# Cross-attention: five banks for the turned values, one matmul of 512 columns against both halves of the values, and the scores' low halves made on GpSimd

**Trace summary.** How to read it: one execution, slowest core, us unless ns; L and a number is a source line. 1 busy time by engine, 2 the same in 40 slices (tenths; PEclk the granted TensorE clock), 3 DMA queues, 4 the chain that set the end, 5 groups by cost and what they waited for, 6 DMA issues and landing times.

```text
span 313.9 us, 8036 instructions
## 1 busy us (share of the span) xinstructions
PE 301.6 (96%) x2244; PEld 286.5 (91%) x2244; DVE 226.4 (72%) x561; ACT 247.6 (79%) x1228; POOL 197.3 (63%) x309
## 2 busy tenths in 40 slices
PE   7999979999999989999999899999999899999993
PEld 7999969999999989999999899999999799999993
DVE  3889886686866886696966866878768866666673
ACT  4999797879787887879787679889785877777780
POOL 1667243667777646767775676677675466777754
PEclk9999999999999999999999999999999999999998
DMA  7940001111121101111111101111111111111101
GB/s 211 345 155 3 3 1 33 53 50 51 33 54 48 46 23 52 50 50 50 50 50 50 52 17 52 49 34 50 50 50 52 50 49 43 48 47 34 33 33 36
DMA packets 18755, 17.61 MB, mean 56 GB/s; under 512 B 1840, under 2 KB 18736, under 8 KB 18736
## 3 DMA queue, kind: packets, MB, share of 16 engines
q1 hardware_dynamic: 18736, 17.36, 18.1%
HBM read 13.16 MB, written 4.19 MB: 55 GB/s over the span
## 4 chain that ended last, share of the span: by engine, by line
PE 84%; DVE 6%; ACT 5%; DMA 2%; issue 1%; POOL 0%; SPq 0%; POOLq 0%; DVEq 0%; ACTq 0%
PE o_bank L417 36%; PE s_bank L389 33%; PE t_bank L408 12%; DVE a_all L678 2%; DMA raw_k<-in_L_xattn_W_K_dram 2%; ACT probs L499 1%; DVE vo_room L635 1%; PE t_bank L373 1%; PE t_bank L326 1%; PE s_bank L326 1%; DVE vo_room L752 1%; ACT a_room L492 1%; ACT pair_room L549 1%; ACT pair_room L544 1%; DVE bn_raw L721 1%
## 5 line engine op out<-in xcount | busy, mean ns | idle before, releaser
L499 ACT ACTIVATE probs<-s_bank,neg_max 128x77 f32<-128x77 f32 x512 | 159.4, 375 | 48.4 <-DVE neg_max L702 48.4
L882 POOL TENSOR_TENSOR probs<-probs,inv_sum 128x462 f32<-128x462 f32 (+1 forms) x94 | 88.9, 955 | 81.8 <-DVE inv_sum L707 81.8
L499 ACT ACTIVATION_READ_ACCUMULATOR probs<-s_bank,neg_max 128x1 f32 x512 | 131.2, 257 | 0.0
L389 PE MATMUL s_bank<-a_room,xt 128*128 128x462 f32 (+1 forms) x576 | 122.6, 356 | 0.0
L417 PEld LDWEIGHTS o_bank<-vo_room,pt 128*128 128x128 f32 (+1 forms) x960 | 118.3, 188 | 1.5
L417 PE MATMUL o_bank<-vo_room,pt 128*128 128x256 f32 (+1 forms) x960 | 119.2, 281 | 0.0
L389 PEld LDWEIGHTS s_bank<-a_room,xt 128*128 128x128 f32 x576 | 95.2, 189 | 5.8 <-issue 0.2
L702 DVE TENSOR_REDUCE neg_max<-s_bank 128x6 f32<-128x462 f32 (+1 forms) x96 | 55.6, 579 | 17.2 <-PE s_bank L389 16.7
L635 DVE TENSOR_TENSOR pt<-t_bank,pt 128x512 fp32r<-128x512 f32 (+1 forms) x96 | 51.6, 592 | 0.3 <-ACT pt L507 0.3
L707 DVE RECIPROCAL inv_sum<-exp_sum 128x6 f32<-128x6 f32 (+1 forms) x96 | 17.5, 182 | 44.7 <-ACT probs L499 44.7
L507 ACT ACTIVATE pt<-t_bank 128x512 fp32r<-128x512 f32 (+1 forms) x96 | 44.1, 543 | 1.1 <-PE t_bank L408 1.1
(11 more groups left out here) (89 smaller groups left out, 240.2 us busy)
## 6 DMA issues: line engine op xcount, KB each, us to landing
xt_raw<-in_x_t_dram SPq DMA_DIRECT2D x32, 128.0 KB, 2.0
x_res<-in_x_dram SPq DMA_DIRECT2D x32, 128.0 KB, 2.0
out_dram<-o_tile SPq DMA_DIRECT2D x32, 128.0 KB, 1.7
raw_k<-in_L_xattn_W_K_dram SPq DMA_DIRECT2D x4, 256.0 KB, 4.6
raw_q<-in_W_Q_t_dram SPq DMA_DIRECT2D x4, 256.0 KB, 5.9
raw_v<-in_L_xattn_W_V_dram SPq DMA_DIRECT2D x4, 256.0 KB, 6.4
raw_o<-in_L_xattn_W_O_dram SPq DMA_DIRECT2D x4, 256.0 KB, 6.8
ctx_raw<-in_ctx_t_dram SPq DMA_DIRECT2D x1, 308.0 KB, 3.0
```

What stands on the lines that cost most here:

```text
L389: last = nc.tensor.matmul(s_bank[s][:, 0:hi - lo], xt[par][:, st, c, :], a_rows[:, bass.ds(a_slot(b, mv) * ND + c, 1), lo:hi].rearrange("p ...
L499: last = nc.scalar.activation(probs[par][:, h * LK:(h + 1) * LK], s_bank[s][:, (h - h0) * LK:(h - h0 + 1) * LK], ACT.Exp, bias=neg_max[:, ...
L882: nc.gpsimd.tensor_tensor(view, view, inv_sum[:, par, h0:h1].unsqueeze(2).to_broadcast([P, h1 - h0, LK]), ALU.mult).then_inc(scaled, 1)
```

**Timings so far.**

- time, median of 3 runs: 316.41 us (316.21 to 316.44)
- profiled execution, its own time: 315.77 us, span 313.9 us
- granted TensorE clock, mean: 0.996
- TensorE busy: 301.6 us (96%)
- ScalarE busy: 247.6 us (79%)
- VectorE busy: 226.4 us (72%)
- GpSimd busy: 197.3 us (63%)

**Computes.**

```python
Qh = (Q @ W_Q).reshape(B, Lq, H, D_K).transpose(0, 2, 1, 3)
Kh = (K @ W_K).reshape(B, Lk, H, D_K).transpose(0, 2, 1, 3)
Vh = (V @ W_V).reshape(B, Lk, H, D_V).transpose(0, 2, 1, 3)
scores = jnp.einsum('bhqd,bhkd->bhqk', Qh, Kh) / jnp.sqrt(jnp.float32(D_K))
attn = jax.nn.softmax(scores + mask, axis=-1)
ctx = jnp.einsum('bhqk,bhkd->bhqd', attn, Vh)
x = Q + ctx.transpose(0, 2, 1, 3).reshape(B, Lq, H * D_V) @ W_O
mu = jnp.mean(x, axis=-1, keepdims=True)
var = jnp.mean(jnp.square(x - mu), axis=-1, keepdims=True)
return (x - mu) * jax.lax.rsqrt(var + LN_EPS) * ln_gamma + ln_beta
```

**Patch.**

- The values' halves now lie side by side (`vo_wide`), and a chunk's high half of probabilities meets both in one matmul of 512 columns; the low half meets the high values in one of 256 after all of those. The two halves of `o_bank` are added by VectorE in `residual`, in two additions. Pieces of the last chunk are full (128 keys, the rest zeros).
- The turned values of a batch go through five banks in a row (`t_bank` and `o_bank`), with one wait, for the last residual.
- The low halves of `a` are made on GpSimd, one after every step, and their high halves one at a time on ScalarE.
- At a change of batch VectorE does the last residual before the first values' bank.

```diff
@@ -42,7 +42,7 @@
     NJ = H // 2
     PW = 2 * LK
     NC = -(-HK // P)
-    CW = [min(P, HK - c * P) for c in range(NC)]
+    HKP = NC * P
     KB = B * LK
     T = LQ // P
     HEADS = [(0, 4), (4, 10), (10, 16)]
...
@@ -92,7 +92,8 @@
         vo_room = sb("vo_room", [P, 2 * NC * D], F32R)
         a = a_room[:, :].rearrange("p (w c n) -> p w c n", w=4, c=ND)
         a_rows = a_room[:, :].rearrange("p (w n) -> p w n", n=HK)
-        vo = vo_room[:, :].rearrange("p (s c n) -> p s c n", s=2, c=NC)
+        vo = vo_room[:, :].rearrange("p (c s n) -> p s c n", s=2, c=NC)
+        vo_wide = vo_room[:, :].rearrange("p (c n) -> p c n", c=NC)
         wk = a_room[:, 0:W_PARTS].rearrange("p (s c n) -> p s c n", s=2, c=ND)
         ctx_raw = over("ctx_raw", [P, ND, KB], "a", W_PARTS)
         wv = vo_room[:, 0:W_PARTS].rearrange("p (s c n) -> p s c n", s=2, c=ND)
...
@@ -179,6 +180,7 @@
 
         ring = [s_bank[0], s_bank[1], t_bank[0], t_bank[1], t_bank[2], s_bank[2], o_bank[0], o_bank[1]]
         S_RING = [0, 1, 5]
+        vo_bank = [t_bank[0], t_bank[1], t_bank[2], o_bank[0], o_bank[1]]
 
         def a_rows_of(c, j, e):
 
...
@@ -357,20 +359,20 @@
                     pe.wait_ge(wo_lo, j // 2 + 1)
                 by_head(wo, vh, j, ring_free, w_made)
 
-            def vo_banks(b, banks, first=False):
+            def vo_banks(b, first=False):
 
                 if first:
                     w_stored_wait(NF - 2)
                     w_stored_wait(NF - 1)
-                elif banks[0] == 0:
+                else:
                     pe.wait_ge(pt_lo, NT * T * b)
-                for g in banks:
-                    if g >= NT:
-                        pe.wait_ge(vo_lo, NV * b + g - NT + 1)
+                for g in range(NV):
+                    if g == NT + 1 and not first:
+                        pe.wait_ge(y_added, T * b)
                     for c in (2 * g, 2 * g + 1):
                         for dc in range(ND):
                             at = (c % 2) * D + dc * P
-                            last = nc.tensor.transpose(t_bank[g % NT][0:CW[c], at:at + P], key_chunk(vo_all[:, ND * b + dc, :], c), ident[:])
+                            last = nc.tensor.transpose(vo_bank[g][:, at:at + P], key_chunk(vo_all[:, ND * b + dc, :], c), ident[:])
                     last.then_inc(vo_made, 1)
 
             def scores_bank(n, par, s, b, first=False):
...
@@ -400,22 +402,23 @@
                     else:
                         pe.wait_ge(scaled, NS * n + NEEDS[j] + 1)
                     if after_vo is not None:
-                        pe.wait_ge(vo_lo, after_vo + (4, 5, 3)[j])
+                        pe.wait_ge(vo_lo, after_vo + j + 1)
                     else:
                         pe.wait_ge(pt_lo, NT * (n - 1) + j + 1)
                     for i in range(T_CHUNKS[j]):
                         c = 4 * j + i
-                        last = nc.tensor.transpose(t_bank[j][0:CW[c], i * P:(i + 1) * P], key_chunk(probs[par], c), ident[:])
+                        last = nc.tensor.transpose(t_bank[j][:, i * P:(i + 1) * P], key_chunk(probs[par], c), ident[:])
                     last.then_inc(turned, 1)
 
             def mix(n, par):
 
-                work = [(c, HI, m) for c in range(NC) for m in (HI, LO)] + [(c, LO, HI) for c in range(NC)]
-                for i, (c, s, m) in enumerate(work):
-                    if c % 4 == 0 and m == HI:
-                        pe.wait_ge(pt_hi if s == HI else pt_lo, NT * n + c // 4 + 1)
-                    last = nc.tensor.matmul(o_bank[par][:, 0:D], pt[par][0:CW[c], s, c, :], vo[0:CW[c], m, c, :],
-                                            start=(i == 0), stop=(i == len(work) - 1))
+                for s, done in ((HI, pt_hi), (LO, pt_lo)):
+                    wide = 2 * D if s == HI else D
+                    for c in range(NC):
+                        if c % 4 == 0:
+                            pe.wait_ge(done, NT * n + c // 4 + 1)
+                        last = nc.tensor.matmul(o_bank[par][:, 0:wide], pt[par][:, s, c, :], vo_wide[:, c, 0:wide],
+                                                start=(s == HI and c == 0), stop=(s == LO and c == NC - 1))
                 last.then_inc(mixed, 1)
 
             def step(half, par, b, after_vo=None, with_scores=True):
@@ -424,8 +427,6 @@
                 if with_scores:
                     pe.wait_ge(xt_lo, n + 2)
                     scores_bank(n + 1, 1 - par, 0, b)
-                    if after_vo is not None:
-                        vo_banks(b, range(NT, NV))
                     scores_bank(n + 1, 1 - par, 1, b)
                 turn(n, par, after_vo, very_last=not with_scores)
                 if with_scores:
@@ -440,10 +441,10 @@
                     step(4 * b + i, 1, b)
                     step(4 * b + i + 1, 0, b)
                 if not last:
-                    pe.wait_ge(a_lo, NA * (b + 2) - ND)
+                    pe.wait_ge(a_lo, NA * (b + 1) + ND)
                 step(4 * b + 3, 1, b + 1, with_scores=not last)
                 if not last:
-                    vo_banks(b + 1, range(NT))
+                    vo_banks(b + 1)
 
             for j in range(NJ):
                 fold_queries(j)
...
@@ -525,15 +526,16 @@
                     step(T * b + 2 * i + 1, 1)
                     if not last:
                         a_piece_hi(b + 1, i, 0)
-                        a_piece_hi(b + 1, i, 1)
                     step(T * b + 2 * i + 2, 0)
                     if not last:
-                        a_piece_hi(b + 1, i, 2)
+                        a_piece_hi(b + 1, i, 1)
                 if last:
                     turned_hi(T * b + T - 1, 1)
                     return
                 step(T * b + T - 3, 1)
+                a_piece_hi(b + 1, 0, 2)
                 step(T * b + T - 2, 0)
+                a_piece_hi(b + 1, 1, 2)
                 step(T * b + T - 1, 1)
                 for g in range(1, NV):
                     vo_bank_hi(b + 1, g)
...
@@ -716,13 +719,15 @@
 
                 dve.wait_ge(x_res_in[par], 16 * (half + 1))
                 dve.wait_ge(mixed, n + 1)
-                nc.vector.tensor_tensor(y[par][:], o_bank[par][:, 0:D], x_res[par][:], ALU.add).then_inc(y_added, 1)
+                nc.vector.tensor_tensor(y[par][:], o_bank[par][:, 0:D], x_res[par][:], ALU.add).then_inc(y_first, 1)
+                dve.wait_ge(y_first, n + 1)
+                nc.vector.tensor_tensor(y[par][:], o_bank[par][:, D:2 * D], y[par][:], ALU.add).then_inc(y_added, 1)
                 dve.wait_ge(y_added, n + 1)
                 nc.vector.bn_stats(bn_raw[:, par, :], y[par][:]).then_inc(bn_done, 1)
 
             def statistics(n, par):
 
-                dve.wait_ge(consts, 5)
+                dve.wait_ge(zeroed, 1)
                 dve.wait_ge(bn_done, n + 1)
                 nc.vector.bn_aggr(mean_var[:, par, :], bn_raw[:, par, :]).then_inc(stats_done, 1)
 
...
@@ -794,17 +799,10 @@
                     late()
 
             def batch(b, last):
-                def a_early(c):
-                    a_piece_lo(b + 1, c, 0, 3 * c + 1)
-                    a_piece_lo(b + 1, c, 1, 3 * c + 2)
-
-                def a_late(c):
-                    a_piece_lo(b + 1, c, 2, 3 * c + 3)
-
                 step(4 * b, 0, vo_b=b)
                 with dve.Fori(0, 2) as i:
                     step(4 * b + i, 1)
-                    step(4 * b + i + 1, 0, early=None if last else lambda: a_early(i), late=None if last else lambda: a_late(i))
+                    step(4 * b + i + 1, 0)
                 step(4 * b + 2, 1)
                 if last:
                     n = T * b + T - 1
@@ -816,11 +814,15 @@
                     last_norm(n, 4 * b + 3, 1)
                     return
                 step(4 * b + 3, 0)
-                step(4 * b + 3, 1, mask_b=b + 1, early=lambda: vo_first_bank(b + 1))
-                residual(T * b + T - 1, 4 * b + 3, 1)
+
+                def residual_and_vo():
+                    residual(T * b + T - 1, 4 * b + 3, 1)
+                    vo_first_bank(b + 1)
+
+                step(4 * b + 3, 1, mask_b=b + 1, early=residual_and_vo)
+                vo_bank_lo(b + 1, 1)
+                vo_bank_lo(b + 1, 2)
                 statistics(T * b + T - 1, 1)
-                for g in range(1, NT):
-                    vo_bank_lo(b + 1, g)
 
             def a_stores(j):
                 for c in range(ND):
@@ -847,12 +849,12 @@
             max_bank(0, 0, 0, b=0)
             max_bank(0, 0, 1, b=0)
             max_bank(0, 0, 2, b=0)
+            invert_bank(0, 0, 0)
             vo_first_bank(0)
-            invert_bank(0, 0, 0)
+            invert_bank(0, 0, 1)
+            invert_bank(0, 0, 2)
             vo_bank_lo(0, 1)
-            invert_bank(0, 0, 1)
             vo_bank_lo(0, 2)
-            invert_bank(0, 0, 2)
             with dve.Fori(0, B - 1) as b:
                 batch(b, False)
             batch(B - 1, True)
...
@@ -935,16 +937,32 @@
```

(58 more changed lines are left out.)

**Effect.** Change in run time: +1.4%.

The changed kernel takes 320.83 us (median of 4 runs, 319.91 to 321.10) against 316.40 before: ratio 1.0136, 95% interval 1.0116 to 1.0157. It is 4.4 us slower, where 6.4 us less were forecast.

What follows compares the result with a forecast made beforehand. The prediction took TensorE to bound the kernel where the change acts. From 316.4 us it took 2, 4.5 and 0.5 us and added 0.6 us, giving 310.0 us, range 305.5 to 315.5.

Steps and rivals of the forecast that it cites:

- TensorE bounds the kernel, and goes without a gap from group to group: Whole kernel: TensorE is busy 96% of the span, holds 84% of the chain of waits, without gaps in an ordinary tile.
- The wide matmul saves half of a fixed cost per instruction, 2 us: Each tile's probabilities with values: ten fewer matmuls at 12 ns excess would save 3.8 us in 32 tiles; half counted, 2 us.
- Five banks, with VectorE's new order at the change of batch, save 4.5 us: Start and three batch changes: TensorE's idle 3.9 and 1.1 us ahead of the turnings nearly all goes; 4.5 us saved.
- The second addition on VectorE costs 0.6 us: VectorE, every tile: 0.41 us more ahead of maxima and reciprocals, mostly hidden; 0.6 us charged, with the last tile's tail.
- Moving the low halves to GpSimd saves 0.5 us, since GpSimd is 63% busy and has the room: Score weights' low halves: the move clears VectorE's path to the reciprocals and so to the scalings, saving 0.5 us.
- The strongest case for a slower kernel, 320 us: Every tile: scalings 0.3 us late (9 us in all), 512-column matmuls at 250 ns; kernel takes 320 us; slower given 0.11.

**Why the prediction was wrong.**

The kernel became 4.4 us slower (320.83 against 316.40), where 6.4 us less were forecast. The main cause: the low halves of the next batch's score weights, in six pieces, were moved to GpSimd. The last piece stood there behind all of GpSimd's work for one step, and TensorE waited for all six at the start of the next step, the last of the batch. The last low half ended 2.9 us after TensorE was ready, three times, and two of the three stalls were followed by scores and turning at a lowered granted clock. These three steps took 36.0 us after against 24.1 before. With both halves of the same pieces made one step earlier, and nothing else changed, the kernel took 308.39 us instead of 320.83: 12.4 us. With the pieces left late and only the wait moved to the third bank of scores, where they are read, it took 309.02 us. The kernel before with this move alone took 327.70 us, 11.4 us more than without it.

- **TensorE bounds the kernel, and goes without a gap from group to group.** Right for every ordinary tile (7.98 us after, 8.04 before), which is why a wait on it that was not there before cost its full length.
- **The wide matmul saves half of a fixed cost per instruction, 2 us.** Right. A mix (the matmuls of a tile's probabilities with the values) went from 3.56 to 3.50 us, so 10 matmuls fewer gave 6 ns each, half of the 12 ns that the prediction had as upper bound: 1.6 to 1.9 us in 32 tiles. With the wide matmul and its second addition undone, in the kernel with the pieces earlier, the time rose by 1.4 us (309.81 against 308.39), which is what the two terms came to together. The Trainium skill, TensorE: Matmul & The Clock Gate, section "Wait — 56ns, not 53.3ns?", gives about 2.5 ns as the fixed cost of a back-to-back matmul; here 6 ns each were saved, and the measurement stands.
- **Five banks, with VectorE's new order at the change of batch, save 4.5 us.** Right, rather low. From the last mix of a batch to the next, 11.65 us became 10.14, three times (4.5 us), and the start of the first batch gained another 0.8. The 3.9 us of waits for the values' copies are gone. No run separates the banks from VectorE's order.
- **The second addition on VectorE costs 0.6 us.** Right. It shows as 0.3 us in the last tile's tail and as 0.1 us in one turning of each batch (1.38 us instead of 1.25); in a run without the second addition and the wide matmul both were gone. The scalings of an ordinary tile were not late.
- **Moving the low halves to GpSimd saves 0.5 us, since GpSimd is 63% busy and has the room.** This is the step that failed. The room was there: GpSimd took 18 more pieces of 1.07 us and no ordinary tile became longer; the small stalls of the turning (1.46 instead of 1.25 us) did go, six of them, which is 1.2 us gained where 0.5 were counted. Against this stand 11.9 us lost in the three stalled steps, for which the sum had no term. What a busy share cannot show is when the last piece is due. Before, VectorE had split all six 14.5 us ahead of the step that needs them (the last ended at 152.8 us, the step began at 167.3). After, the last one stood in GpSimd's program behind two scalings of 1.9 us that had only begun when TensorE was ready for it (97.74 and 97.82 us). Both orders can be read from the program: behind which step the last piece is split, and in front of which step it is waited for.
- **Is GpSimd too slow for the pieces?** No. One took 1.07 us (median) there and 0.94 us on VectorE before. The Trainium skill, GPSIMD Engine Reference, section "4. When to use GPSIMD", has elementwise operations with two inputs about twice as slow on GpSimd. For these pieces the traces show 1.1 times by the medians, and the measurement decides. With ScalarE's high halves alone one step earlier, and the low halves as late as in the change, the kernel took 321.16 us and the low half still began when the scalings ended, so it was the place in the queue that mattered.
- **The strongest case for a slower kernel, 320 us.** It named nearly the measured time by another path: each scaling late by 0.3 us and matmuls of 512 columns at 250 ns. Neither happened; ordinary tiles became 0.06 us shorter, so the nearness is chance. Its own terms do not give 320 either: 9 and 3 us more and 4.5 less make about 324.

Without the failed step the forecast was near: with the pieces one step earlier the kernel takes 308.4 us, where 310.0 were forecast. It is 7.9 us faster than the kernel before, and the parts above add up to 7.7: about 1.8 for the wide matmul, 5.3 for the changes of batch and the start, 1.2 for the turning, less 0.6.

**What to carry to other kernels.**

When work is moved to an engine with room, a free share is only half of the question: find the last item, the instruction that it stands behind in its new queue, and the wait that needs it, and compare the two moments in the trace. Place such a wait at the first instruction that reads the data, not at the head of the step: here that alone was worth 11.8 us (320.83 to 309.02). And count a stall of the engine that bounds the kernel at more than its length, as the work behind it may run at a lower clock: here 1.4 to 1.7 us more each, behind five of the six stalls of the changed kernel and the one with the move alone.

**What the runs showed of the hardware.**

Idle stretches of TensorE were followed by a lower granted clock in some cases and not in others of nearly the same length. In the changed kernel the stalls of 2.92, 2.87 and 2.87 us were followed by granted clocks of 0.73 (over 6.3 us), 1.00 (from 172 to 185 us) and 0.74 (over 6.5 us); the two low ones cost 1.7 us each. With ScalarE's high halves alone made earlier the pattern came again: the three stalled steps took 12.62, 10.95 and 12.53 us. In the kernel before with the move to GpSimd alone, three stalls of 2.44 us were all followed by slow scores, with a granted clock of 0.54 over 3.7 us behind the first, and those cost 1.4 to 1.6 us each. So the shorter stalls were not spared. The Trainium skill, TensorE: Matmul & The Clock Gate, Part 1, calls the slow level of 1.2 GHz the default that activity lifts. The trace agrees in that the clock came back while TensorE worked: it was 0.73 from 100.7 to 107.0 us and 1.00 from 107 to 120 us. What decides whether a given stall lowers the clock stays open; no run here was made for it.
